# A macaron block on 8 cores: expert 1 as split products in stage 1, expert loads by matrix, expert 7's high part by DMA

## What was changed

Pairs 2 and 3 (expert 1) become split products in phase 0, up and down, and VectorE casts their activations' high parts. The experts' weights are loaded by 16 transfers of one matrix each instead of 8 of two, in the order (1, W1), (0, W1), (2, W1), (0, W2), (1, W2), (2, W2), then expert by expert. ScalarE casts expert 1's W1 inside attention, between the evacuation of the keys and the softmax exponentials; the high part of expert 7 comes by a casting DMA instead of ScalarE, that of expert 1 by ScalarE instead of the DMA. GpSimd computes the first half of expert 1's low part before attention has ended, and takes the rest matrix by matrix in a new order. The transposes of the gates are issued one pair later.

```diff
-GATES_T_AT = (3, 4)
+GATES_T_AT = (4, 4)
-WHOLE_UP = 4
+WHOLE_UP = 2
-HI_ON_DVE = ((4, 5, 6), (1, 4, 7, 10))
+HI_ON_DVE = ((2, 3, 4, 5, 6), (1, 4, 7, 10))
...
-CASTS_FIRST = (2, 0)
-CAST_AHEAD_OF_GATES = (2, 1)
-CASTS_AT = {0: ((3, 0),), 1: ((3, 1),), 2: ((4, 0), (4, 1)), 3: ((5, 0),), 4: ((5, 1),),
-            5: ((6, 0),), 6: ((6, 1),), 9: ((7, 0),), 10: ((7, 1),)}
-DMA_CASTS = (0, 1)
+LOADS = ((1, 0), (0, 0), (2, 0), (0, 1), (1, 1), (2, 1)) + tuple((e, n) for e in range(3, NE) for n in range(2))
+CASTS_FIRST = (1, 0), (2, 0)
+CASTS_AT = {1: ((3, 0),), 2: ((1, 1),), 4: ((4, 0),), 5: ((2, 1), (5, 0)), 6: ((3, 1),), 7: ((6, 0),), 8: ((4, 1),),
+            10: ((5, 1),), 12: ((6, 1),)}
+DMA_CASTS = (0, 7)
+LOWS_EARLY = (3, 0), (1, 1), (4, 0), (2, 1), (5, 0)
+LOWS_NEXT = (3, 1), (6, 0), (4, 1)
+LOWS_LATE = (7, 0), (5, 1), (6, 1), (7, 1), (0, 0), (0, 1)
...
-            for e in range(NE):
-                sp.dma_start(wraw[:, e, :, :], experts[:, e, :, :]).then_inc(w_in[e], 16)
+            for e, n in LOADS:
+                sp.dma_start(wraw[:, e, n, :], experts[:, e, n, :]).then_inc((w1_in, w2_in)[n][e], 16)
...
@@ ScalarE, attention, between the keys' evacuation and the exponentials
-                if k:
+                if k == 0:
+                    cast_w_hi(*CASTS_FIRST[0])
+                else:
                     for n, t in enumerate(ORDER):
...
@@ ScalarE, the loop of pairs
                 if k == 0:
-                    cast_w_hi(*CASTS_FIRST)
+                    cast_w_hi(*CASTS_FIRST[1])
                 for p in range(NPAIR):
                     relu(k, p)
-                    if k == 0 and p == 0:
-                        cast_w_hi(*CAST_AHEAD_OF_GATES)
...
@@ GpSimd
             residual_bias(0)
+            pool.wait_ge(diag_done, TL)
+            split_w_lo(1, 0, slice(0, W_HALF))
             pool.wait_ge(zlo_done, 1)
-            for e in range(len(DMA_CASTS), CASTS_AHEAD_OF):
-                split_w_lo(e)
-            pool.wait_ge(w_in[NE - 1], 16)
-            for e in DMA_CASTS:
-                cast_w_hi(e)
-            for e in range(CASTS_AHEAD_OF, NE):
-                split_w_lo(e)
-            for e in DMA_CASTS:
-                split_w_lo(e)
+            split_w_lo(1, 0, slice(W_HALF, HID))
+            split_w_lo(2, 0, slice(0, W_HALF))
+            split_w_lo(2, 0, slice(W_HALF, HID))
+            for e, n in LOWS_EARLY:
+                split_w_lo(e, n)
+            pool.wait_ge(w2_in[NE - 1], 16)
+            cast_w_hi(NE - 1)
+            for e, n in LOWS_NEXT:
+                split_w_lo(e, n)
+            cast_w_hi(0)
+            for e, n in LOWS_LATE:
+                split_w_lo(e, n, slice(0, W_HALF if (e, n) == (NE - 1, 1) else HID))
             pool.wait_ge(dpow_done, 1)
             pool.tensor_tensor(dmask[:, :, :], dpow[:, :, :], shp[:, 0, :, :], ALU.mult).then_inc(dmask_done, 1)
```

More of the change, by code:

```diff
@@ L63 @@
 W_HALF = PAIR * P
-CASTS_FIRST = (2, 0)
-CAST_AHEAD_OF_GATES = (2, 1)
-CASTS_AT = {0: ((3, 0),), 1: ((3, 1),), 2: ((4, 0), (4, 1)), 3: ((5, 0),), 4: ((5, 1),),
-            5: ((6, 0),), 6: ((6, 1),), 9: ((7, 0),), 10: ((7, 1),)}
-DMA_CASTS = (0, 1)
+LOADS = ((1, 0), (0, 0), (2, 0), (0, 1), (1, 1), (2, 1)) + tuple((e, n) for e in range(3, NE) for n in range(2))
[6 more added lines that the diff above has]
+LOWS_LATE = (7, 0), (5, 1), (6, 1), (7, 1), (0, 0), (0, 1)
 DPOW_AT = NPAIR - 1
-CASTS_AHEAD_OF = 7
 def macaron(nc, x, experts, attn_weights, params, identity, decay_shapes, out, gate_rows):
@@ L182, in macaron @@
             sem(n) for n in ("ident_set", "wqk_in", "wrest_in", "params_in", "shapes_in"))
-        w_in = [sem(f"w_in{e}") for e in range(NE)]
+        w1_in, w2_in = ([sem(f"{n}_in{e}") for e in range(NE)] for n in ("w1", "w2"))
         zeros_set, mhalf_set = sem("zeros_set"), sem("mhalf_set")
@@ L374, in up_whole @@
                 if p % PPE == 0:
-                    pe.wait_ge(w_in[e], 16)
+                    pe.wait_ge(w1_in[e], 16)
                 free = bank_free(k, p)
@@ L392, in up_high @@
                 e, d = p // PPE, (p % PPE) * PAIR + i
-                if k == 0 and d == 0:
+                if k == 0 and d == 0 and e not in DMA_CASTS:
                     pe.wait_ge(w1hi_done[e], 1)
-                if d == 0 or p == WHOLE_UPS[k]:
-                    pe.wait_ge(w1lo_done[e], 1)
                 if i == 0:
-                    pe.wait_ge(*bank_free(k, p))
+                    pe.wait_ge(w1lo_done[e], p % PPE + 1)
+                    free = bank_free(k, p)
+                    if free:
+                        pe.wait_ge(*free)
                 dst = pair_bank(k, p)[:, i * SEQ:(i + 1) * SEQ]
@@ L433, in down @@
                 if MODE[k][p] == WHOLE:
+                    if k == 0:
+                        pe.wait_ge(w2_in[e], 16)
                     pe.wait_ge(relu_done, PAIR * (NPAIR * k + p + 1))
@@ L440, in down @@
                     if p % PPE == 0:
-                        if k == 0:
+                        if k == 0 and e not in DMA_CASTS:
                             pe.wait_ge(w2hi_done[e], 1)
@@ L523, in cast_w_hi @@
             def cast_w_hi(e, n):
-                act.wait_ge(w_in[e], 16)
-                cols = slice(0, W_HALF if (e, n) == (NE - 1, 1) else HID)
-                act.copy(whi[:, e, n, cols], wraw[:, e, n, cols]).then_inc((w1hi_done, w2hi_done)[n][e], 1)
+                act.wait_ge((w1_in, w2_in)[n][e], 16)
+                act.copy(whi[:, e, n, :], wraw[:, e, n, :]).then_inc((w1hi_done, w2hi_done)[n][e], 1)
             def log_variance(k, n):
@@ L912, in cast_w_hi, with split_w_lo @@
                 pool.dma_start(whi[:, e, :, :], experts[:, e, :, :]).then_inc(whi_in[e], 16)
[L914 to L922, removed]
+            def split_w_lo(e, n, cols=slice(0, HID)):
+                if e in DMA_CASTS:
+                    pool.wait_ge(whi_in[e], 16)
+                    pool.wait_ge((w1_in, w2_in)[n][e], 16)
+                else:
+                    pool.wait_ge((w1hi_done, w2hi_done)[n][e], 1)
+                pairs = (cols.stop - cols.start) // W_HALF
+                pool.tensor_tensor(wlo[:, e, n, cols], wraw[:, e, n, cols], whi[:, e, n, cols].bitcast(F32), ALU.subtract
+                                   ).then_inc((w1lo_done, w2lo_done)[n][e], pairs)
             pool.memset(eps_col[:, :], EPS).then_inc(eps_set, 1)
```

## The computation

```python
def ffn(x):                        # used twice, as stage 1 and as stage 3
    a = softmax((x@Wq+bq) @ (x@Wk+bk).T / sqrt(128)) @ (x@Wv+bv) @ Wo + bo
    x = x + a
    gates = softmax(x @ Wg + bg)                      # 8 experts
    hmid = relu(einsum('bsh,ehd->bsed', x, W1) + b1)  # 512 hidden columns each
    eout = einsum('bsed,edh->bseh', hmid, W2) + b2
    return x + einsum('bse,bseh->bsh', gates, eout)

x = x + 0.5 * ffn(layernorm(x))
x = x + decay_retrieval(layernorm(x))   # causal scores times decay ** distance, times x
x = x + 0.5 * ffn(layernorm(x))
```

## Baseline

| quantity | value |
|---|---|
| time, median of 3 runs | 80.86 us (80.64 to 80.89) |
| time of the profiled execution itself | 78.97 us |
| its span, first to last instruction, slowest core | 77.1 us (all cores 76.7 to 77.1) |
| granted clock of every core | 1.000 |
| TensorE busy | 71.0 us, 92% |
| VectorE busy | 54.7 us, 71% |
| ScalarE busy | 53.5 us, 69% |
| GpSimd busy | 28.0 us, 36% |
| moved by DMA | 8.40 MB |

### One profiled run, no edit

How to read it: one execution, slowest core, us unless ns; L and a number is a source line. 1 busy time by engine, 2 the same in 40 slices (tenths; PEclk the granted TensorE clock), 3 DMA queues, 4 the chain that set the end, 5 groups by cost and what they waited for, 6 DMA issues and landing times.

```text
span 77.1 us, 1588 instructions; the slowest of 8 cores (76.7 to 77.1 us)
## 1 busy us (share of the span) xinstructions
PE 71.0 (92%) x533; PEld 66.9 (87%) x533; DVE 54.7 (71%) x150; ACT 53.5 (69%) x139; POOL 28.0 (36%) x38
## 2 busy tenths in 40 slices
PE   3969999989999999999999897899999999999970
PEld 3939879859999999999979695799999999999950
DVE  1247867292298698999689657768675989999860
ACT  1553652999999999998053568259999998996000
POOL 5023400899999977099992040000000000000000
PEclk9999999999999999999999999999999999999999
DMA  0969999995029958910000000000006800000002
GB/s 0 184 162 195 274 333 325 327 378 223 11 32 206 324 199 176 308 59 0 0 0 0 0 0 0 0 0 8 4 0 206 338 0 8 0 4 0 0 0 68
DMA packets 3207, 8.40 MB, mean 109 GB/s; under 512 B 496, under 2 KB 1280, under 8 KB 3200
## 3 DMA queue, kind: packets, MB, share of 16 engines
q1 hardware_dynamic: 2480, 7.10, 30.8%
q0 software_dynamic: 288, 1.05, 5.0%
q10 hardware_dynamic: 432, 0.16, 0.8%
HBM read 8.16 MB, written 0.15 MB: 108 GB/s over the span
## 4 chain that ended last, share of the span: by engine, by line
PE 38%; POOL 27%; DMA 21%; DVE 4%; SPq 3%; ACT 2%; issue 2%; DVEq 0%; POOLq 0%
POOL wlo L921 23%; DMA wraw<-experts 13%; DMA whi<-experts 8%; PE up_ps L400 5%; PE down_ps L453 5%; PE down_ps L450 5%; PE down_ps L449 5%; PE up_ps L401 5%; PE up_ps L406 5%; PE up_ps L387 2%; POOL dmask L952 1%; PE down_ps L351 1%; PE down_ps L437 1%; SPq L279 1%; POOL total L955 1%
## 5 line engine op out<-in xcount | busy, mean ns | idle before, releaser
L921 POOL TENSOR_TENSOR wlo<-wraw,whi 128x512 fp32r<-128x512 f32 (+1 forms) x16 | 19.8, 1270 | 8.3 <-ACT whi L526 6.0
L588 ACT ACTIVATE hF<-up_ps,pcol 128x256 f32<-128x256 f32 x42 | 17.3, 474 | 2.0 <-PE up_ps L387 1.8
L400 PE MATMUL up_ps<-zhi,wlo 128*128 128x256 f32 x54 | 16.1, 298 | 0.0
L406 PE MATMUL up_ps<-zlo,whi 128*128 128x256 f32 x54 | 15.2, 281 | 0.0
L401 PE MATMUL up_ps<-zhi,whi 128*128 128x256 f32 x54 | 15.1, 280 | 0.0
L453 PE MATMUL down_ps<-hlo,whi 128*128 128x256 f32 x52 | 14.7, 283 | 0.0
L449 PE MATMUL down_ps<-hhi,wlo 128*128 128x256 f32 x52 | 14.7, 282 | 0.0
L450 PE MATMUL down_ps<-hhi,whi 128*128 128x256 f32 x52 | 14.7, 282 | 0.0
L740 DVE TENSOR_TENSOR hlo<-hF,hhi 128x512 fp32r<-128x512 f32 x15 | 10.3, 689 | 3.0 <-ACT hhi L595 2.5
L400 PEld LDWEIGHTS up_ps<-zhi,wlo 128*128 128x128 f32 x54 | 10.3, 190 | 0.2
L401 PEld LDWEIGHTS up_ps<-zhi,whi 128*128 128x128 f32 x54 | 10.3, 190 | 0.1
(11 more groups left out here) (138 smaller groups left out, 123.3 us busy)
## 6 DMA issues: line engine op xcount, KB each, us to landing
wraw<-experts SPq DMA_DIRECT2D x8, 512.0 KB, 11.1
gbc<-gate_rows SPq DMA_DIRECT2D x4, 512.0 KB, 5.4
whi<-experts POOLq DMA_DIRECT2D x2, 512.0 KB, 6.6
shp<-decay_shapes SPq DMA_DIRECT2D x1, 384.0 KB, 6.9
wattn<-attn_weights SPq DMA_DIRECT2D x1, 132.0 KB, 4.0
wattn<-attn_weights SPq DMA_DIRECT2D x1, 128.0 KB, 2.8
xs<-x_rows SPq DMA_DIRECT2D x1, 64.0 KB, 2.6
xs<-x_rows ACTq DMA_DIRECT2D x1, 64.0 KB, 2.8
```

Of the source, the lines that this page charges most:

```text
L400: pe.matmul(dst, w1lo[:, e, tile(d)], zhi[:, :], start=True, stop=False)
L406: last = pe.matmul(pair_bank(k, p)[:, i * SEQ:(i + 1) * SEQ], w1hi[:, e, tile(d)], zlo[:, :], start=False, stop=True)
L588: act.activation(h, up, ACT.Relu, bias=pcol[:, COL_B1 + n:COL_B1 + n + 1]).then_inc(relu_done, 1)
L921: pool.tensor_tensor(wlo[:, e, n, cols], wraw[:, e, n, cols], whi[:, e, n, cols].bitcast(F32), ALU.subtract).then_inc((w1lo_done, w2lo_don ...
```

## Expected

The prediction took TensorE as packed in phase 0, with ScalarE close behind. Its terms, -0.3 (end of phase) - 0.3 (retrieval) + 0.4 (attention) = -0.2 us, gave 80.6 us, range 79.8 to 81.4.

## Measured

Change in run time: +4.9%.

| | before | after |
|---|---|---|
| median of 7 runs | 80.81 us (79.21 to 80.89) | 84.31 us (83.39 to 88.14) |
| ratio, after to before | | 1.049, 95% interval 1.034 to 1.065 |
| profiled execution, its own time | 78.97 us | 83.39 us |
| spans of the cores | 76.7 to 77.1 us | 76.9 to 81.5 us |

The kernel became slower by about 5%, where 80.6 us (79.8 to 81.4) had been forecast.

The account below looks back on a forecast made before the run.

Parts of the forecast that it names:

- The step that failed: GpSimd in phase 0: low parts begin earlier in order of need, so the decay mask should be done before `total` is wanted.
- ways to the other side: Attention: the strongest was the matrix landing at 8.8 us or later, exponentials a whole microsecond late, 81.3 us.
- Attention: ScalarE's cast of about 0.6 us inside attention fits only if the matrix lands by 7.8 us; 0.4 us of delay.
- The end of the phase: End of phase 0: TensorE loses 0.8 us of work, but last down products wait for ScalarE's high parts; 0.3 us gain.
- The retrieval: With the decay mask done before `total` is wanted, the retrieval waits for ScalarE's evacuation instead; 0.3 us of gain.
- The rival: Raised after the measurement, without a chance: slow attention on cores 1, 2, 3 and 5, not expert 7, sets the time.

## Review

### Why the prediction was wrong

**The main cause.** The change lets a casting DMA make expert 7's high part, 512 KB, which TensorE wants for the up product of pair 14 near 31 us. GpSimd issued it at 22.8 to 25.4 us, while the gate rows' broadcast and the decay shapes were moving, and it took 5.8 to 8.7 us to land. On the slowest core it landed at 31.9 us; with 1.3 us of subtraction on GpSimd behind it, TensorE stood still from 30.9 to 33.4 us, and from 35 to 38.5 us it ran at the lower of its two clock levels, 1.2 GHz (granted clock 0.51, 16 matmuls in 3 us where core 4, which did not wait, did 24). The sum over that core against core 4: the gated sum `total` starts at 42.20 instead of 37.62 us, 4.6 us, of which 0.5 is a later start, about 2.5 the stall and the rest, some 1.6, the clock and waits behind it. The spans differ by the same 4.6 us. Three runs bear it out. With the transfer issued 4.6 us sooner the time fell from 84.31 to 81.12 us (from 4.9% above the kernel before to 1.3%, a rest that no run takes apart in full). With the cast given back to ScalarE it was 81.45 us. With the transfer alone put into the kernel before, that kernel went from 80.76 to 83.22 us, with a stall of 2.2 us at the same product. That its landing is late is shown; that the gate rows' broadcast makes it late is argued, from 3.9 us on idle engines and from a run in which the broadcast fell wholly over it and it took up to 10.6 us.

**The step that failed.** The forecast said that GpSimd "begins its low parts earlier and keeps its order of need", and counted 0 us for expert 7's high part coming by DMA instead of from ScalarE. It never asked when that input of expert 7's low part arrives. What stood there was a stall of up to 2.5 us and the lower clock behind it, by far the largest term of the outcome. The trace of the kernel before held a warning, on its core 3:
```profile
L912 POOL DMA_DIRECT2D whi<-experts x2: 551/670/788, 26.5 to 27.3; - x2
...
DMA to landing us min/median/max: 6.4/6.6/6.9
```
```profile
32.96 5.04 POOL L921 TENSOR_TENSOR wlo<-wraw,whi 128x512 fp32r<-128x512 f32 x4 [2.28 <-DMA whi<-experts]
```
Before, the same kind of transfer, issued at 26.0 to 27.3 us, took 4.2 to 6.9 us over all cores, and GpSimd waited up to 2.3 us for it, harmlessly, since those parts were only wanted in phase 1. Issued at 23.3 with 6.6 us to landing and 1.3 us of subtraction, the part is ready at 31.2, about when TensorE wants it: no slack at all, and what the landing takes longer than 6.6 us is a stall. The stall was outside the forecast's list of ways to the other side, too, which had only the cast inside attention.

**Attention.** The forecast took 0.4 us for ScalarE's cast between the keys and the exponentials, expecting the matrix at 8.0 to 8.6 us. It landed at 7.1 to 7.8 us, and on the cores with fast attention the exponentials started 1.58 us after the keys' evacuation did, exactly as before: 0 instead of 0.4. The estimate took back half of a 512 KB load at 200 GB/s from its landing; the smaller transfer gained more on the core it was read from, 4.9 us to landing instead of 7.7, and over all cores 4.9 to 5.6 instead of 6.3 to 7.7. So this term was 0.4 us too large, and the one way to a slower kernel that the forecast had named did not occur.

**The end of the phase.** The forecast gave TensorE 0.8 us less work and let 0.3 us of it show. That most would not show was right; the 0.3 us did not show either. From the first exponential to the start of `total` six cores of the kernel before took 29.2 to 29.4 us, core 4 of the changed kernel 29.43, and the quickest core with the transfer issued sooner 29.4. TensorE, ahead by its saved work, now waits for the gated sums, 0.5 us on core 4 of the changed kernel and up to 1.3 us with the transfer issued sooner. Where this was followed back, these sums waited for the broadcast of the gate rows. On core 6 of the changed kernel their store left 1.3 us sooner than before but came back no sooner, as it stood in line behind weight loads that ended later.

**The retrieval.** The forecast gained 0.3 us by having GpSimd's decay mask done before `total`. That was read from core 3, and was true of cores 3 and 4 only; on the other six the mask was done before, or just as, `total` was wanted. And GpSimd gave it back: from `total` to the residual bias of phase 1 the changed kernel takes 6.67 us on every core, six cores of before 6.1 to 6.3. In that stretch GpSimd stands idle for 0.36 us with no releaser, ahead of `row_std`, here on core 4:
```profile
39.19 0.23 POOL L967 TENSOR_SCALAR neg_half_mean<-mv 128x2 f32<-128x2 f32 x1 [0.69 <-DVE mv L658]
39.78 0.73 POOL L970 TENSOR_TENSOR row_std<-var_eps,mhalf 128x2 f32<-128x2 f32 x1 [0.36 <-issue]
```
The gap was not there before, nor with expert 7's cast on ScalarE, nor with its transfer put into the kernel before. What it is stays open.

**The rival.** On four cores of the changed kernel attention took about 1.8 us longer, its matmuls twice as far apart. It does not need the change: one core did the same in a kernel whose attention was that of before, and the time fell by 3.2 us without touching attention. Nor did it make the changed kernel's slowest core: two cores with slow attention and no stall took 79.1 and 79.2 us, the core with the longest stall and fast attention 81.5. It does blur small differences: where no core stalled for expert 7 (transfer issued sooner, or cast on ScalarE) the slowest core was one with slow attention, and the profiled execution of before, 78.97 us, was one of those without it, below the median of 80.81.

### What to carry to other kernels

When an operand's production is moved from an engine to a DMA, write down the landing time that the trace shows for such a transfer, under the traffic of the moment at which it will be issued, and compare issue + landing + what follows with the moment of need; harmless waits for the same transfers before are the best rows for it. Issue it away from other traffic that is still to come: here 4.6 us sooner gave back 3.2 us. And read all cores, not only the slowest: a gain that rests on one core's row may be no gain on the others, and a stall on one of eight is the time of all.

### What the runs showed of the hardware

- The same 512 KB casting transfer took 3.8 to 4.1 us on idle DMA engines, 4.6 to 5.2 us beside the last weight loads, and 4.9 to 11.4 us when issued at 22.7 to 25.6 us, in the stretch of the gate rows' broadcast, with large differences between cores of one run. The Trainium skill, "DMA: Bandwidth & Descriptors", section "Queues, rings and completion order", says that each DMA engine takes turns between the queues that have work, packet by packet. The trace shows sharing, but not an even one by bytes: 512 KB in 8.6 us are 60 GB/s, of 260 GB/s that core 6 moved between 24 and 31 us.
- A small store behind large loads on the same queue is slow: from the store of the 8 KB of gate rows to the broadcast that waits for it 1.4, 2.9 and 5.3 us passed, on cores whose loads ended at about 18.5, 19.5 and 21.5 us, with the store issued at 19.5, 18.2 and 18.0 us.
- A stall of about 2.5 us on TensorE was followed, 1.6 us after work had begun again, by about 3.5 us at half the clock. The Trainium skill, "TensorE: Matmul & The Clock Gate", Part 1, says that idleness throttles the array to 1.2 GHz and activity releases it; on core 6 the fall came when TensorE was working again, on core 0, behind a stall of 2.2 us, as it took up work. The length of the stall alone does not tell: the clock fell behind 1.6 us on core 7 of the changed kernel, and stayed at 1.00 behind 2.3 us on core 7 with the filler matmuls and behind 2.6 us on core 6 with the decay shapes loaded sooner.
- The granted clock's record can read 1.00 where matmuls are twice as far apart (0.43 against 0.22 us in attention, on four of eight cores): the spacing of like instructions is the surer sign.
